# Causal attention: scores in 64-row halves of the array, triangular zeros set by GpSimd, norm roots by Ln and Exp, batch loop unrolled

### What is the reference?

```python
def _L0_ffn_ref(x, ...):          # mixture of 8 experts, top 2, plus a shared expert
    ...
def _L0_attn_ref(x, w_qkv, w_proj, q_gain):
    ...
    qkv = ternary_linear(x, w_qkv)             # 16 query heads, 4 key/value heads, 8 wide
    q, k = (rms_norm(q), rms_norm(k))
    q = apply_rotary_emb(q, cos, sin)
    k = apply_rotary_emb(k, cos, sin)
    q = q * q_gain.astype(q.dtype)[None, None, :, None]
    kr = jnp.repeat(k, rep, axis=2)
    vr = jnp.repeat(v, rep, axis=2)
    scores = jnp.einsum('bqhd,bkhd->bhqk', q, kr) * scale
    causal = jnp.tril(jnp.ones((seqlen, seqlen), dtype=bool))
    scores = jnp.where(causal[None, None], scores, jnp.asarray(-jnp.inf, scores.dtype))
    probs = jax.nn.softmax(scores, axis=-1)
    y = jnp.einsum('bhqk,bkhd->bqhd', probs, vr).reshape(bsz, seqlen, dim)
    return ternary_linear(rms_norm(y), w_proj)

x = x + 0.5 * _L0_ffn_ref(_layernorm(x, axis=-1), ...)
x = x + _L0_attn_ref(_layernorm(x, axis=-1), ...)
x = x + 0.5 * _L0_ffn_ref(_layernorm(x, axis=-1), ...)
```

### What was edited?

The mask and an identity are packed as two 64-row halves, repeated in both halves of the rows. Score matmuls take only the 64 rows of their own head, key tiles are no longer doubled, and a matmul in rows 0 to 63 and one in rows 64 to 127 write different PSUM banks. In `maximum` the mask is now added by two 64-row matmuls, and the heads of a group are taken in another order, two at a time at most. In `scores` the two halves alternate, and no mask is added: GpSimd sets zeros in the exponentials of the diagonal blocks with an affine select, and `values` waits for that. Instead of the power, ScalarE computes exp(-0.5 ln v) and GpSimd refines it with one Newton step of four operations (`refine`). The hardware loop over the batches is unrolled.

```diff
-C_ID, C_BEFORE, C_MASK_KQ, C_MASK_QK, C_COS, C_SIN, C_EKEY, C_EOFF = 0, 128, 256, 384, 512, 544, 576, 584
+C_ID, C_BEFORE, C_HALF, C_MASK_QK, C_COS, C_SIN, C_EKEY, C_EOFF = 0, 128, 256, 384, 512, 544, 576, 584
...
+def packed(table):
+
+    words = np.ascontiguousarray(table, np.float32).view(np.uint32) >> 16
+    return (words[:, 0::2] | (words[:, 1::2] << 16)).astype(np.uint32).view(np.float32)
+
+
+def by_halves(table):
+
+    both = table.reshape(2, HS, P).transpose(1, 0, 2).reshape(HS, 2 * P)
+    return packed(np.concatenate([both, both]))
...
-    c[:, C_MASK_KQ:C_MASK_KQ + P] = np.where(i[None, :] >= i[:, None], 0.0, MASKED)
-    c[:, C_MASK_QK:C_MASK_QK + P] = np.where(i[None, :] <= i[:, None], 0.0, MASKED)
+    c[:, C_HALF:C_HALF + P] = by_halves(np.eye(P))
+    c[:, C_MASK_QK:C_MASK_QK + P] = by_halves(np.where(i[None, :] <= i[:, None], 0.0, MASKED))
...
+        halves = lambda at: cst[:, at:at + P].bitcast(BF16).rearrange("p (v c) -> p v c", v=2)
+        half_id, mask_qk = halves(C_HALF), halves(C_MASK_QK)
...
-                kt = [t_(f"kt{i}", [P, 2 * NKV, SEQ], BF16) for i in range(2)]
+                kt = [t_(f"kt{i}", [P, NKV, SEQ], BF16) for i in range(2)]
...
-                MAX = [(t, h, n, P * (t + 1)) for g in range(GROUPS) for t, n in enumerate((4, 2, 1, 1))
-                       for h in range(REP * g, REP * (g + 1), n)]
+                MAX = [(t, REP * g + r, n, P * (t + 1)) for g in range(GROUPS) for t, n in enumerate((2, 2, 1, 1))
+                       for r in range(REP // n)]
...
-                    [(0, 1, 0), (0, 3, 384), (1, 1, 512), (1, 3, 896)], [(2, 1, 0), (2, 3, 384), (3, 1, 512), (3, 3, 896)],
-                    [(0, 2, 0), (1, 2, 256), (2, 2, 512), (3, 2, 768)],
+                    [(0, 1, 128), (1, 1, 640), (0, 3, 0), (1, 3, 512)], [(2, 1, 128), (3, 1, 640), (2, 3, 0), (3, 3, 512)],
+                    [(0, 2, 0), (1, 2, 512), (2, 2, 256), (3, 2, 768)],
...
-                    for i in (-3, -2, -1, 0):
-                        turn(i, i % 2)
-                    with eng.Fori(0, (BATCH - 4) // 2) as ii:
-                        if mine:
-                            mine.enter(ii, steps)
-                        for u in range(2):
-                            turn(2 * ii + 1 + u, (1 + u) % 2)
-                        if mine:
-                            mine.leave((BATCH - 4) // 2)
-                    for i in range(BATCH - 3, BATCH + 1):
+                    for i in range(-3, BATCH + 1):
...
-                            if late(b, EARLY):
-                                pool.wait_ge(A["ms_made"], b + 1)
-                                mine.link(pool.tensor_tensor(ms[:, 2, :], ms[:, 1, :], neg_half[:, 0:TPB * HK], ALU.pow))
+                            if b >= EARLY:
+                                pool.wait_ge(A["roots_made"], b + 1)
+                                mine.link(refine(mine, pool, ms[:, 2, :], ms[:, 1, :], ms[:, 0, :]))
                                 pool.tensor_tensor(rs[:], ms[:, 2, :].rearrange("p (t h) -> p t h", h=HK),
                                                    bcast_at(gain20[:], 1, TPB), ALU.mult).then_inc(A["rs_made"], 1)
...
+                        def scores(b, p, j, c):
+
+                            pool.wait_ge(A["exp_made"], NS * GROUPS * b + NS * j + c + 1)
+                            at = pm[j % 2][:, c, :]
+                            if c < 2:
+                                diag, pattern = at.rearrange("p (r q) -> p r q", r=2)[:, :, 0:P], [[0, 2], [1, P]]
+                            elif c == NS - 1:
+                                diag, pattern = at.rearrange("p (r q) -> p r q", r=REP)[:, :, 0:P], [[0, REP], [1, P]]
+                            else:
+                                diag, pattern = at.rearrange("p (r k q) -> p r k q", r=2, q=P)[:, :, 0:2, :], [[0, 2], [0, 2], [1, P]]
+                            pool.affine_select(out=diag, in_=diag, pattern=pattern, base=0, channel_multiplier=-1,
+                                               compare_op=ALU.is_ge, fill=0.0).then_inc(A["masked"], 1)
...
-                            for u in range(2):
-                                rows = slice(u * HS, (u + 1) * HS)
-                                dst = kt[p][rows, 4 * i:4 * i + 4, :].rearrange("p (j u) c -> p j u c", u=2)[:, :, u, :]
-                                last = act.copy(dst, ps_b(BM)[rows, :].rearrange("p (j c) -> p j c", c=SEQ))
-                            last.then_inc(A["k_kept"], 1)
+                            act.copy(kt[p][:, 2 * i:2 * i + 2, :].rearrange("p a c -> p (a c)"), ps_b(BM)).then_inc(A["k_kept"], 1)
...
-                            if not late(b, EARLY):
-                                act.wait_ge(A["ms_made"], b + 1)
+                            act.wait_ge(A["ms_made"], b + 1)
+                            if b < EARLY:
                                 act.activation(ms[:, 2, :], ms[:, 0, :], ACT.Sqrt).then_inc(A["roots_made"], 1)
+                            else:
+                                act_steps.link(act.activation(ms[:, 0, :], ms[:, 1, :], ACT.Ln))
+                                act.activation(ms[:, 2, :], ms[:, 0, :], ACT.Exp, scale=-0.5).then_inc(A["roots_made"], 1)
...
-                                for z in kt:
-                                    last = dve.memset(z[:], 0.0)
-                                last.then_inc(A["zeroed"], 1)
...
-                            dve.tensor_reduce(negm[:, t, h:h + w], src, AX, ALU.max, negate=True).then_inc(A["m_reduced"], 1)
+                            dve.tensor_reduce(negm[:, t, h:h + 2 * w - 1:2], src, AX, ALU.max, negate=True).then_inc(A["m_reduced"], 1)
...
-                            bank = ps[:, BX + n % 2, :]
+                            u = h % 2
+                            bank, rows = ps[:, BX + u, :], slice(u * HS, (u + 1) * HS)
+                            assert u == n % 2
                             for i in range(w):
-                                head = h + i
-                                pe.matmul(bank[:, i * keys:(i + 1) * keys], qt[p][:, head // 2, t * P:(t + 1) * P],
-                                          kt[p][:, 2 * j + head % 2, 0:keys], start=True, stop=False)
-                                mm = pe.matmul(bank[:, (i + 1) * keys - P:(i + 1) * keys], ident_b[:], mask_qk[:],
-                                               start=False, stop=True)
+                                pe.matmul(bank[:, i * keys:(i + 1) * keys], qt[p][rows, h // 2 + i, t * P:(t + 1) * P],
+                                          kt[p][rows, j, 0:keys], start=True, stop=False)
+                                for v in range(2):
+                                    mm = pe.matmul(bank[:, (i + 1) * keys - P:(i + 1) * keys], half_id[rows, v, :], mask_qk[rows, v, :],
+                                                   start=False, stop=(v == 1))
                             mm.then_inc(A["m_made"], 1)
...
                             for r, k, o in SCORES[c]:
-                                out_ = ps[:, bank + o // 512, o % 512:o % 512 + SEQ - k * P]
-                                pe.matmul(out_, kt[p][:, 2 * j + r % 2, k * P:(k + 1) * P], qt[p][:, 2 * j + r // 2, k * P:SEQ],
-                                          start=True, stop=False)
-                                mm = pe.matmul(out_[:, 0:P], ident_b[:], mask_kq[:], start=False, stop=True)
+                                rows = slice(r % 2 * HS, (r % 2 + 1) * HS)
+                                assert o // 512 == r % 2
+                                mm = pe.matmul(ps[:, bank + r % 2, o % 512:o % 512 + SEQ - k * P], kt[p][rows, j, k * P:(k + 1) * P],
+                                               qt[p][rows, 2 * j + r // 2, k * P:SEQ], start=True, stop=True)
                             mm.then_inc(A["s_made"], 1)
...
-                                pe.wait_ge(A["exp_made"], NS * (g + 1))
+                                pe.wait_ge(A["masked"], NS * (g + 1))
```

More of the change, by code:

```diff
@@ L85, in constants @@
     return c
-def late(i, than):
-    return not isinstance(i, int) or i >= than
 class Steps:
@@ L110, in link @@
         self.wait()
[L112 to L119, removed]
 def bcast(ap, n):
@@ L151, in build @@
         ones_b = sb("ones_b", [P, P], BF16)
-        mask_kq = sb("mask_kq", [P, P], BF16)
-        mask_qk = sb("mask_qk", [P, P], BF16)
+        halves = lambda at: cst[:, at:at + P].bitcast(BF16).rearrange("p (v c) -> p v c", v=2)
+        half_id, mask_qk = halves(C_HALF), halves(C_MASK_QK)
         gain20 = sb("gain20", [P, NH + NKV])
@@ L556, in _ @@
                             dve.tensor_copy(ident_b[:], cst[:, C_ID:C_ID + P])
-                            dve.tensor_copy(before_b[:], cst[:, C_BEFORE:C_BEFORE + P])
-                            dve.tensor_copy(mask_kq[:], cst[:, C_MASK_KQ:C_MASK_KQ + P])
-                            dve.tensor_copy(mask_qk[:], cst[:, C_MASK_QK:C_MASK_QK + P]).then_inc(S["consts_b"], 1)
```

(77 more changed lines are left out.)

### Where does the old version spend its time?

The page is one execution under the profiler, slowest core; times in us unless marked ns, Lnnn a source line. Parts: engine busy times, 40 slices in busy tenths (PEclk is TensorE's granted clock), DMA queues, the critical chain, the costliest instruction groups (busy, mean ns, idle before and its releaser), DMA issues. The chain is left out here.

```text
span 1129.9 us, 18638 instructions
## 1 busy us (share of the span) xinstructions
PE 932.7 (83%) x6703; PEld 696.8 (62%) x6755; DVE 746.5 (66%) x1452; ACT 595.3 (53%) x987; POOL 383.0 (34%) x338
## 2 busy tenths in 40 slices
PE   0899999999901577999989999999499999999960
PEld 0776887998801345555555555555287688899960
DVE  5566476788708686778777887671546656678850
ACT  2542355676601526778676776747344145567740
POOL 4000644257751202452515241000100154435674
PEclk9998999999955588999999999999789899999995
DMA  5202132134332000000000000000010213214324
GB/s 152 75 10 47 45 84 66 42 71 82 29 38 63 0 1 1 2 2 2 1 4 2 2 3 1 2 1 2 28 47 14 66 30 107 52 45 86 55 26 95
DMA packets 63325, 41.90 MB, mean 37 GB/s; under 512 B 12864, under 2 KB 57408, under 8 KB 63168
## 3 DMA queue, kind: packets, MB, share of 16 engines
q1 hardware_dynamic: 47680, 28.27, 8.6%
q0 software_dynamic: 14080, 10.82, 7.2%
q10 hardware_dynamic: 1472, 1.58, 0.4%
HBM read 26.63 MB, written 15.99 MB: 38 GB/s over the span
## 5 line engine op out<-in xcount | busy, mean ns | idle before, releaser
L1258 DVE TENSOR_REDUCE a_negm<-ps 128x1 bf16<-128x384 f32 (+3 forms) x352 | 217.6, 641 | 66.6 <-PE ps L1352 63.9
L457 ACT ACTIVATE silu<-ps 128x512 f32<-128x512 f32 (+1 forms) x256 | 132.9, 519 | 243.7 <-PE ps L809 243.4
L680 DVE TENSOR_TENSOR h<-ps,silu 128x512 f32<-128x512 f32 (+1 forms) x256 | 150.7, 589 | 166.6 <-ACT silu L457 162.7
L1165 ACT ACTIVATE a_pm<-ps 128x1024 f32<-128x1024 f32 x160 | 164.1, 1028 | 77.2 <-PE ps L1373 75.4
L686 DVE TENSOR_TENSOR h_lo<-h,h_hi 128x320 fp32r<-128x320 f32 (+1 forms) x224 | 147.6, 659 | 0.3
L401 POOL DMA_INDIRECT y_rows<-second,sidx x80 | 127.8, 1597 | 54.7 <-issue 41.9
L1350 PE MATMUL ps<-a_kt,a_qt 128*128 128x128 bf16 (+3 forms) x488 | 128.9, 309 | 15.9 <-DVE a_negm L1258 14.1
L463 ACT CAST h_hi<-h 128x320 fp32r<-128x320 f32 (+1 forms) x224 | 116.9, 522 | 7.5 <-DVE h L680 7.5
L1371 PE MATMUL ps<-a_qt,a_kt 128*128 128x384 bf16 (+3 forms) x484 | 108.9, 297 | 5.1 <-DMA a_qt<-a_nmt 3.9
L378 POOL DMA_INDIRECT first<-xn_rows,gidx x80 | 80.2, 1002 | 96.5 <-PE ps L809 84.2
L1350 PEld LDWEIGHTS ps<-a_kt,a_qt 128*128 128x128 bf16 x512 | 51.3, 101 | 95.3 <-DVE a_negm L1258 65.0
(11 more groups left out here) (227 smaller groups left out, 2085.5 us busy)
## 6 DMA issues: line engine op xcount, KB each, us to landing
xn_rows<-xn SPq DMA_DIRECT2D x16, 256.0 KB, 2.4
y_rows<-x SPq DMA_DIRECT2D x16, 256.0 KB, 2.3
wraw<-rg SPq DMA_DIRECT2D x16, 256.0 KB, 2.6
wraw<-ru SPq DMA_DIRECT2D x16, 256.0 KB, 3.0
wraw<-rd SPq DMA_DIRECT2D x16, 256.0 KB, 4.3
x<-x_in SPq DMA_DIRECT2D x4, 512.0 KB, 6.1
x<-y_rows SPq DMA_DIRECT2D x8, 256.0 KB, 5.1
out<-y_rows SPq DMA_DIRECT2D x4, 512.0 KB, 5.8
```

The lines of the kernel that those rows point to most:

```text
L457: act.activation(s_[:, n % 2, 0:width(n)], ps[:, 2 * (n % 2), 0:width(n)], ACT.Silu).then_inc(S["silu_made"], 1)
L680: dve.tensor_tensor(h_[:, n % SPLITS, 0:w], ps[:, 2 * (n % 2) + 1, 0:w], s_[:, n % 2, 0:w], ALU.mult)\
L1165: act.activation(pm[j % 2][:, c, :], ps[:, bank:bank + 2, :].rearrange("p b c -> p (b c)"), ACT.Exp, scale=SC).then_inc(A["exp_made"], 1)
L1258: dve.tensor_reduce(negm[:, t, h:h + w], src, AX, ALU.max, negate=True).then_inc(A["m_reduced"], 1)
```

### How long did it take before?

| | |
|---|---|
| median of 3 runs | 1126.02 us |
| profiled execution, its time / span | 1131.69 us / 1129.9 us |
| TensorE matmul (PE) busy | 932.7 us, 83% |
| VectorE (DVE) busy | 746.5 us, 66% |
| ScalarE (ACT) busy | 595.3 us, 53% |
| GpSimd (POOL) busy | 383.0 us, 34% |
| mean granted TensorE clock | 0.926 |

### What did the forecast say?

Attention was taken as bound by TensorE: 28 and 35 us saved, 28 added, about 35 less; with reductions, zeros and small gains about 30 us in sum, so 1096 us, range 1062 to 1119.

### Faster or slower?

New time over old: 1.0338, so slower.

The changed kernel took 1165.85 us in the median of 4 runs (1160.21 to 1166.88), 1.0338 times the time of before (95% interval 1.0298 to 1.0377): about 38 us slower, where 1096 us, 30 us faster, had been forecast.

What follows compares the result with a forecast made beforehand.

Steps and rivals of the forecast that it cites:

- Four more reductions a batch: In the pass of the maxima VectorE gets 32 more reductions in all, some 5 us.
- 63 us less on TensorE: In the pass of the exponentials, 28 us for masks taken away and 35 us for matmuls overlapping in different halves.
- The second mask: In the pass of the maxima, where little overlaps, a second mask matmul adds 28 us on TensorE.
- the masks of the second pass: In the pass of the exponentials 512 masks at 0.055 us go away, 28 us less on TensorE.
- the overlap of its halves: In the pass of the exponentials, 512 matmuls holding the array about 70 us overlap in two halves, saving 35 us.
- VectorE's 80%: In attention VectorE, at 80%, must fit nearly all its work between TensorE's, so the path gains less than 35 us.
- The strongest case against: In attention the halves don't overlap, the passes cancel and waits of 0.5 us in 32 groups leave about 1140 us; slower: 0.10.
- GpSimd's zeros: Between exponential and values, 0.5 or 1 us a piece, partly waited for once in each of 32 groups: 5 to 10 us.
- a few us: Fewer key copies on ScalarE, the dropped power and the unrolled loop together give back a few us.

### Why was the prediction wrong?

The kernel became about 38 us slower because the row maxima, in 64-row matmuls, ran at a lower granted TensorE clock, about 30 us by the ratios and 18 of them seen in the trace of attention, and because each head's mask there takes two matmuls instead of one, about 15 us. Four more reductions a batch, in another order, would be the remaining 5. Against this, the rest of the change gained only about 12 us, where the forecast had counted 63 us less on TensorE in the pass of the exponentials: by an estimate from the traces about half of that went into changes between 64-row and 128-row matmuls, which the forecast put at nothing.

- **The clock was taken as given.** The sum used durations at 2.4 GHz, since the stretches that it read had a granted clock of 1.00, and it had no term for the clock. In the changed kernel the first batch's maxima ran at 1.2 GHz from end to end (a granted clock of 0.50, as a share of 2.4 GHz): 48.1 us instead of 36.0, with TensorE busy for 38.9 of them; and the clock fell again within later batches. With the same matmuls, columns and order, but over all 128 rows, that stretch had a clock of 0.92 and took 38.0 us, and the kernel 1140.55 us instead of 1165.85 (1.0072 times the time of before, 1.0043 to 1.0101, for 1.0338, 1.0298 to 1.0377; the 2.66% between them are 30 us). Of the 25.4 us between the two profiled spans 10.1 lie in the first batch's maxima and 8.3 in the seven batches behind them; 7.0 us lie ahead of the first maximum and behind the last, and nothing here shows what made those. From the first maximum to the end of the last batch's the clock was 0.88 in the changed kernel and 0.98 over 128 rows. All four measured kernels with 64-row matmuls in the maxima, those with only the masks or only the key products in 64 rows among them, had 0.50 in the first batch's maxima; the four without had 0.76 to 0.92. That this is the clock, and not the halves themselves, is seen where both forms had 2.4 GHz: 48.0 and 45.2 us for the last two batches in halves, 49.0 and 47.5 us over 128 rows; a fuller batch took 51.3 us in halves (in the kernel with GpSimd's power put back) and 51.4 us over 128 rows. The Trainium skill, in "TensorE: Matmul & The Clock Gate", section What's actually happening, has the throttled state as the default, which activity releases; the trace agrees in that the clock was 0.50 when attention began, with TensorE busy for 7.2 of the 40 us up to 380 us (9.9 in the kernel before, at 0.50 too), and rose within the first batch's maxima in the kernel before (0.82 in their 36.0 us). Why matmuls in 64 rows left it low, with TensorE busy for 38.9 of 48.1 us, stays open.

- **The second mask was seen, but set off against a saving that came only in small part.** The forecast had 28 us for it, as TensorE time set off against a saving elsewhere on TensorE. Added twice over 128 rows instead of once, it cost 15 us of the kernel's time (1140.55 against 1126.11 us; ratios to before 1.0072 and 0.9938, the latter 0.9911 to 0.9965); a batch at full clock took 51.4 us with two masks and 49.0 with one. It stands between the key product and the reduction that waits for it. That a saving in the other pass can't make up for time added there is argued, not shown.

- **The step that failed in the gain: 63 us less on TensorE, taken as the path's.** Of these, 28 us were the masks of the second pass and 35 us the overlap of its halves. The masks are gone and the halves do overlap: four matmuls of 1024 columns in all held the array for 0.23 us ahead of another 64-row matmul. But with the pass of the maxima put back and all the rest of the change kept, the kernel took 1117.61 us, only 1.1% less than before (ratio 0.9893, 0.9814 to 0.9971). Two things stand between. First, the change of form, put at nothing: TensorE loses about 0.1 us at each change between 64-row and 128-row matmuls, and in that kernel nearly every one of the 160 pieces of the second pass stands between 128-row matmuls. Such a piece then holds the array for 0.33 us and not 0.23, and 0.1 more for the change into it, which is nearly the 0.44 us that its columns would take one after another. With 314 changes in attention that is an estimated 31 us of the 63; the changed kernel has 428 changes, 43 us. Second, the path: TensorE was busy for 37 of 40 us, but it passes two PSUM banks back and forth with VectorE, and VectorE was busy for 40.0 of a batch's 48.3 us in that kernel, and for 39.0 of 48.9 before. TensorE's weight loads for the maxima then waited for the reductions for 92.3 us, 65.0 before: part of what TensorE saved became a longer wait. VectorE still waited 45.2 us for TensorE there (63.9 before), so that neither engine alone sets the pace. One batch of the kernel with the maxima put back (window, its length, the busy us of PE, PEld, DVE, ACT and POOL, the granted clock as a share of 2.4 GHz, DMA share, GB/s):

```profile
516.90:565.20 48.30, 42.93 (x416) 20.22 (x412) 40.01 (x77) 38.28 (x50) 19.61 (x40) 1.00 0.01 2
```

and from the page of the same kernel the weight loads of the maxima's products of queries and keys:

```profile
L1357 PEld LDWEIGHTS ps<-a_kt,a_qt 128*128 128x128 bf16 x512 | 50.6, 100 | 126.7 <-DVE a_negm L1265 92.3
```

The prediction had named VectorE's 80% and let it take a few us off the gain. A stage at 80% that works in turn with the "bottleneck" through two buffers has to be reckoned with it. How much of the 63 us went to this wait alone no run here shows.

- **The strongest case against was the wrong one.** It was that the halves don't overlap and the values wait for GpSimd's zeros. The halves overlapped, though the changes of form took back most of what this gave. The zeros cost 0.57 us a piece in the mean (90.8 us in 160), where 0.5 to 1 us had been estimated, and TensorE's wait for them is small: 4.2 us ahead of the values' matmuls in the whole profile, where 5 to 10 us had been estimated. The line of the changed kernel's page (count, busy us, mean ns, idle before and releaser):

```profile
L1386 PE MATMUL ps<-a_pm,a_v 128*32 128x512 f32 (+3 forms) x1024 | 101.1, 468 | 4.2 <-POOL a_pm L1092 4.2
```

- **The small terms.** The power exchanged for a logarithm and an exponential changed nothing that can be measured: with the power back the kernel took 1165.82 us. Four more reductions a batch, estimated at 5 us, came out at 5 us together with their new order, within the uncertainty of the times; in the traces a batch at full clock took 49.0 us with them and 48.2 without. The unrolled loop was not run alone. Nor do the forecast's terms quite add up to its 30 us: 35 us less 5 for the reductions and 5 to 10 for the zeros leave 20 to 25, and "a few us" had to give the rest.

### What carries over to other kernels?

Before a saving on the busiest engine is counted, see whom it works in turn with: if two engines pass two buffers back and forth and the second is at 80%, part of the saving comes back as waiting, and work that is added between them is likely to lie on the path. When matmuls are made smaller, look at the granted clock of the stretches with the least work, above all the first of a stage, and not only at the steady ones. And count the changes of form before the gain of the halves is counted: short pieces in 64 rows among 128-row matmuls lost to the changes most of what their overlap gave, and a mix of 64 and 128 rows within one chain of matmuls cost more than either.

### What did the runs show of the hardware?

- A change from 128-row to 64-row matmuls or back leaves about 0.1 us empty: 0.32 instead of 0.22 us after a main of 512 columns. With mains over 128 rows, masks in 64 rows took the kernel to 1214.55 us, and masks over 128 rows to 1140.55 us.
- Four matmuls of 1024 columns in all, in alternating halves of the rows, held the array for 0.23 us ahead of a 64-row matmul and for 0.33 us ahead of a 128-row one; at 0.22 us for 512 columns, one after another would take 0.44 us.
- The same matmuls, by count and columns, had a granted clock of 0.50 in 64 rows and of 0.92 over 128 rows in the first batch's maxima. At 2.4 GHz in both, a batch lasted about equally long (51.3 us in halves, 51.4 over 128 rows). With only the masks or only the key products in 64 rows it was 0.50 too.
- GpSimd's affine select takes 572 ns in the mean for pieces of 512 and 256 elements per partition, and TensorE waited 4.2 us in all for its 160 pieces.
